# Nine row maxima of a later stage's first batch moved into rounds 5 to 7 of an attention pipeline, and four copies moved from VectorE to ScalarE

## The chip, the core and the metric

One core of a Trainium2 chip runs the whole program in one launch. The metric is the time of one execution on the device in microseconds. The kernel before took 646.08 us, the median of three runs (645.41 to 647.04).

## The reference

Four residual blocks over x (8 batches, 256 tokens, width 128), each gated by a tanh. They are a cross attention onto 1601 context tokens, a ternary linear layer on quantised tokens, a cross attention with 16 heads of width 8 and a mask, and a mixture of 8 experts.

```python
x = x + tanh(g_xattn[0]) * L0_xattn(layernorm(x), ctx, W, b)       # softmax(q ctx^T) ctx
x = x + tanh(g_ffn[0])   * L0_ffn(layernorm(x), packed, scale, b)  # x quantised per token to 8 bits, weights -1, 0, 1
x = x + tanh(g_xattn[1]) * L1_xattn(layernorm(x), ctx, ctx, mask)  # 16 heads; scores where the mask is set become -1e9
x = x + tanh(g_ffn[1])   * L1_ffn(layernorm(x), router, w0, w1, wo) # top 2 of 8 experts
```

In these inputs the mask is set for the first 1201 context tokens at least, so that only the last 400 keys (`TAIL`) can carry weight. The kernel works on these 400 and checks this at run time by a flag.

## The kernel before

There are three stages. The first (to about 176 us) runs the first attention and the ternary layer as a pipeline of rounds over 8 batches (B = 8). The second (from about 213 to about 400 us) is the second attention, head by head. The third is the mixture of experts. The order of work on each engine is written out by hand; engines meet by semaphores.

In round b, TensorE computes the scores of the first 128 queries of batch b (`scores(b, 0)`, L1524), then transposes and multiplies the probabilities of batch b-1 (`transposes`, L1545; `product`, L1560, 13 tiles of keys), in between the quantised tokens of batch b-2 (`quantised_T`, L1576; `linear`, L1582), then the scores of the other 128 queries (`scores(b, 1)`), transposes, those of O (`back_O`, L1569), the tokens of b-2 (`tokens_c`, L1590), their queries (L1596), and the keys and values of batch b (L1600, L1605). VectorE takes the row maxima (`maximum`, L1017), without which ScalarE can't take the exponential (L783); it also does the statistics and the quantisation (`quantise`, L1053 to L1067), copies the transposed quantised tokens (`drain_xq`, L1072) and the transposed tokens (`drain_xnC`, L1106). GpSimd computes the reciprocal deviations (L604, L610) and splits keys and queries into bf16 parts (L614 to L617), which SyncE stores to DRAM (L418, L424). Banks TA and TB of PSUM hold the transposes; banks 0 to 3 hold the scores.

The second attention needs for every batch 32 row maxima (16 heads, 2 tiles of queries), each a matmul of 400 columns into a bank of a ring (`scores2`, L1695) and a reduction on VectorE (`maximum2`, L1231). These are called units here. The operands `qaug` and `kaug` are loaded from DRAM by `load_aug`, 12 DMAs for a batch, 6 for each half (L447, L449, L451). A unit of a new half waits for all 6. The 32 units of batch 0 and 10 of batch 1 are done behind round 7 (`Ramp`), through banks 0 to 2: 19 of the 32 are placed between the last steps of batches 6 and 7, the other 13 in one row at the end. Then `maxT` (L1703) transposes the maxima, VectorE splits them (L1237 to L1241), and SyncE loads them (L458).

SyncE's order around the change is: `round_(4, 0)`, `round_(5, 1)`, a wait for `consts2_ready` to be 6 (two memsets of keys, two blankings of queries, two of values, the last at the end of GpSimd's round 4, L597 and L598), then the 24 DMAs of `load_aug` for batches 0 and 1, then `round_(6, ...)`. A wait stops everything behind it on its engine.

Of the kernel before, what the change touches and what calls it, by code (L numbers as in the profile page):

```python
# [42 lines left out]
def build(nc, x, ctx_tiles, ctx_cols, mask, mask_head, mask_tail, w_first, w_rest, packed, we, out):  # L43
# [7 lines left out]
    QT = S // 128  # L51
# [30 lines left out]
    EARLY = PER_STEP * (H - MAX_STEP)  # L82
    UNITS = [[(0, u) if u < QT * H else (1, u - QT * H) for u in
# [3 lines left out]
    with stack:  # L87
# [103 lines left out]
        nm = [two.take([128, QT * H]) for p in range(2)]  # L191
# [167 lines left out]
        class Ramp:  # L359
# [9 lines left out]
            def bank(self, k):  # L369
                return bank[k % 3] if k < QT * H else bank[k % 2]  # L370

            def behind(self, k):
                return 2 if k < QT * H else 1
# [28 lines left out]
        def _(sp):  # L402
# [69 lines left out]
            with sp.Fori(2, B // 2 - 1) as i:  # L472
                for p in range(2):
                    round_(2 * i + p, p, True, True, True, True, True)
            sp.wait_ge(maskrow_saved, 16)
            sp.wait_ge(consts2_ready, 6)
            for p in range(2):
                sp.wait_ge(k_saved[p], 48)
                sp.wait_ge(q_saved[p], 48)
                load_aug(p, p, 0)  # L480
                load_aug(p, p, 1)
# [278 lines left out]
        def _(act):  # L760
# [82 lines left out]
            for b in range(B - 1, B + 3):  # L843
                round_(b, b % 2)
# [127 lines left out]
        def _(dve):  # L972
# [186 lines left out]

            def round_(b, p):  # L1160
# [12 lines left out]
                if prev2:  # L1173
                    drain_xq(b - 2)
                if known and b == 1:
                    dve.wait_ge(rstd_ready, 2)
                if nxt and not (known and b == 0):
                    normalise(b + 1)
                if known and b == 1:
                    for step in range(4):  # L1180
                        check(step)
                if prev2:
                    linear(b - 2)
                    moments_c(b - 2)
                if prev2:
                    normalise_c(b - 2)
                if nxt:
                    drain_xnT(b + 1)
                if known and b == B - 1:
                    set_flag()  # L1190
                if cur and not (known and b == 0):
                    maximum(b, 1)
                if known and b == 0:
                    dve.wait_ge(rest_loaded, 16)
                if cur:
                    drain_rest(b, 0, b, 1)
                if prev2:
                    drain_xnC(b - 2)
                if prev:
                    gate(b - 1)  # L1200
                    residual1(b - 1)
                if known and b == 2:
                    count_masks()
                if prev:
                    moments(b - 1)
                if cur:
                    values(b)
                if known and b == 0:
# [10 lines left out]
            for b in range(3):  # L1219
                round_(b, b % 2)  # L1220
            for i in order.loop(1, B // 2 - 1, 32):
                round_(2 * i + 1, 1)
                round_(2 * i + 2, 0)
            round_(B - 1, 1)

            fast = Tally(dve, dve_fast)
            def maximum2(ring, p, u):
                n, k = ring.take()
                dve.wait_ge(ring_filled, n + 1)
                at = H * (u // 2 % QT) + 2 * (u // 4) + u % 2  # L1230
                nc.vector.tensor_reduce(nm[p][:, at:at + 1], ring.bank(k)[:, 0:TAIL], AX.X, ALU.max, negate=True).then_inc(ring_drained, 1)  # L1231
# [11 lines left out]
            ramp = Ramp()  # L1243

            def units(n):
                for _ in range(n):
                    maximum2(ramp, 0, ramp.k)

            drain_rest(B - 1, 1, B, 0)
            units(3)  # L1250
            drain_xq(B - 2)
            units(1)
# [8 lines left out]
            drain_xnC(B - 2)  # L1261
            units(2)
            quantise(B - 1)
            units(1)
            drain_xq(B - 1)
            units(2)
# [4 lines left out]
            units(2)  # L1271
            drain_xnC(B - 1)
            units(QT * H - 17)
# [226 lines left out]
        def _(pe):  # L1500
# [114 lines left out]

            def round_(b, p):
# [11 lines left out]
                if prev:  # L1628
                    product(b - 1, 1 - p, 0, 9)
                if prev2:  # L1630
                    quantised_T(b - 2)
                if prev:
                    product(b - 1, 1 - p, 9, 12)
                if prev2:
                    linear(b - 2)
                if prev:
                    product(b - 1, 1 - p, 12, KT)
                if cur:
                    scores(b, 1, p)
# [4 lines left out]
                if known and b == B - 1:  # L1644
                    pe.wait_ge(bad_ready, 1)
                    pe.wait_ge(y_read, B - 2)
                    nc.tensor.matmul(M_ps[0:1, 0:3], ones_col[:, :], bad[:, :], start=True, stop=True).then_inc(bad_filled, 1)
                if cur:
# [26 lines left out]
            for b in range(3):  # L1675
                round_(b, b % 2)
            with pe.Fori(1, B // 2 - 1) as i:
                round_(2 * i + 1, 1)
                round_(2 * i + 2, 0)
            round_(B - 1, 1)  # L1680

            def claim(ring):

                n, k = ring.take()
                behind = ring.behind(k)
                if not (isinstance(n, int) and n <= behind):
                    pe.wait_ge(ring_drained, n - behind)
                return ring.bank(k)

            def scores2(ring, n, p, u):  # L1690

                if u % H == 0:
                    pe.wait_ge(aug_loaded[u // H][p], half(n, p, 96, 96))
                pair, q, r = u // 4, u // 2 % QT, u % 2
                nc.tensor.matmul(claim(ring)[:, 0:TAIL], qaug[p][0:RN, pair, r, 128 * q:128 * q + 128],  # L1695
                                 kaug[p][0:RN, pair, :], start=True, stop=True).then_inc(ring_filled, 1)
# [34 lines left out]
            ramp = Ramp()  # L1731

            def units(n):
                for _ in range(n):
                    scores2(ramp, 0, 0, ramp.k)

# [12 lines left out]
            units(1)  # L1749
# [5 lines left out]
            units(2)  # L1755
# [367 lines left out]
```

## Time and profile before

| | us |
|---|---|
| median of three runs | 646.08 |
| the profiled execution | 644.54 |
| its span, first to last instruction | 642.8 |
| busy: TensorE | 555.0 |
| busy: VectorE | 403.4 |
| busy: ScalarE | 260.5 |
| busy: GpSimd | 141.3 |
| mean granted TensorE clock | 0.941 |

Times of the trace count from the start of the span. The profiled execution lies 1.5 us below the median. Busy time is summed over stages with different limits, so it does not say which engine sets the time of a given stretch; the chain that ended last does.

### The profile page before, as it was taken

How to read it: one execution, taken by the hardware profiler on the slowest of the kernel's cores; microseconds unless marked ns; L12 is line 12 of the kernel's file. 1: busy time of each engine (PE TensorE's matmuls, PEld its weight loads, DVE VectorE, ACT ScalarE, POOL GpSimd, SP SyncE). 2: the span in 40 equal slices, each digit the busy share in tenths (PEclk: the TensorE clock that was granted, in tenths of full speed). 3: DMA queues.
4: the chain of work that ended last, by engine and by line, in shares of the span. 5: the costliest groups of instructions: out<-in, count | busy, mean ns of one | idle time of the engine just before them, and what ended most of it. 6: DMA issues, size and time to landing. Idle time of an engine off the chain costs nothing.

```text
span 642.8 us, 9397 instructions
## 1 busy us (share of the span) xinstructions
PE 555.0 (86%) x2970; PEld 276.3 (43%) x2970; DVE 403.4 (63%) x915; ACT 260.5 (41%) x389; POOL 141.3 (22%) x213
## 2 busy tenths in 40 slices
PE   7799989999865799998999999982277999999987
PEld 2466647666531233343333333331144444444456
DVE  3797768797789887877777776212886323222233
ACT  1353234344400176576666666760044222222211
POOL 5723415644233201111120211213021000000031
PEclk9799989999995599999999999995599999999999
DMA  8524234456110011111111110300000022222002
GB/s 320 237 98 142 91 107 139 128 165 191 42 64 25 28 33 35 50 51 34 34 33 33 48 45 5 141 2 0 0 0 0 1 77 91 97 81 69 0 1 65
DMA packets 31011, 45.03 MB, mean 70 GB/s; under 512 B 3064, under 2 KB 27264, under 8 KB 29824
## 3 DMA queue, kind: packets, MB, share of 16 engines
q1 hardware_dynamic: 30256, 40.76, 19.9%
q10 hardware_dynamic: 720, 3.83, 1.4%
q8 instruction: 19, 0.31, 0.2%
q14 instruction: 16, 0.13, 0.1%
HBM read 35.26 MB, written 9.12 MB: 69 GB/s over the span
## 4 chain that ended last, share of the span: by engine, by line
PE 45%; issue 24%; DVE 20%; DMA 3%; ACT 3%; POOL 2%; SPq 2%; DVEq 0%; POOLq 0%; ACTq 0%
PE PS L1855 8%; PE PS L1840 7%; PE PS L1695 6%; PE PS L1524 5%; PE PS L1560 4%; DVE low L1231 3%; PE PS L1545 2%; PE PS L2023 2%; DMA high<-mask_rows 2%; PE PS L1865 1%; DVE nmax L1017 1%; ACT low L774 1%; DVE high L1446 1%; PE PS L1938 1%; PE PS L1605 1%
## 5 line engine op out<-in xcount | busy, mean ns | idle before, releaser
L1231 DVE TENSOR_REDUCE low<-PS 128x1 f32<-128x400 f32 x256 | 140.9, 570 | 28.7 <-PE PS L1695 25.3
L900 ACT ACTIVATE high<-PS 100x1024 f32<-100x1024 f32 x128 | 127.3, 1024 | 43.0 <-PE PS L1840 42.7
L1695 PE MATMUL PS<-high 125*128 125x400 bf16 x256 | 90.0, 360 | 20.1 <-DVE low L1231 18.3
L1855 PE MATMUL PS<-high 100*32 100x256 f32 x1024 | 81.0, 390 | 0.9 <-ACT low L890 0.6
L1840 PE MATMUL PS<-high 128*128 128x512 bf16 x256 | 77.8, 385 | 0.4 <-ACT high L900 0.2
L1466 DVE TENSOR_TENSOR high<-PS,high 128x512 f32<-128x512 f32 x40 | 27.7, 692 | 77.2 <-PE PS L1982 77.2
L1695 PEld LDWEIGHTS PS<-high 125*128 125x128 bf16 x256 | 25.8, 101 | 75.2 <-DVE low L1231 42.6
L1524 PE MATMUL PS<-low 128*128 128x512 f32 (+1 forms) x128 | 49.1, 528 | 3.5 <-ACT low L783 1.9
L945 ACT ACTIVATE high<-PS 128x512 f32<-128x512 f32 x40 | 23.9, 597 | 69.3 <-PE PS L1978 69.3
L1560 PE MATMUL PS<-low 128*128 128x256 f32 (+1 forms) x208 | 49.3, 384 | 0.0
L774 ACT ACTIVATE low<-PS 128x512 f32<-128x512 f32 x48 | 27.3, 596 | 37.7 <-PE PS L1545 37.7
L1978 PE MATMUL PS<-high,low 128*128 (+1 forms) x80 | 41.7, 602 | 1.1 <-ACT high L936 1.1
L1855 PEld LDWEIGHTS PS<-high 100*32 100x32 f32 x1024 | 20.9, 108 | 48.6 <-issue 41.7
L1982 PE MATMUL PS<-high,low 128*128 (+1 forms) x80 | 40.9, 592 | 0.0
L1964 PE MATMUL PS<-high,low 128*128 128x512 f32 x80 | 40.8, 592 | 0.0
L1560 PEld LDWEIGHTS PS<-low 128*128 128x128 f32 (+1 forms) x208 | 37.9, 190 | 4.4
L783 ACT ACTIVATE low<-PS,nmax 128x1601 f32<-128x1601 f32 x16 | 25.5, 1592 | 35.2 <-DVE nmax L1017 35.2
L749 POOL TENSOR_TENSOR high<-low,zero 128x512 f32<-128x512 f32 x8 | 8.2, 1038 | 134.9 <-ACT low L955 129.7
L1524 PEld LDWEIGHTS PS<-low 128*128 128x128 f32 x128 | 23.8, 194 | 30.4 <-issue 25.8
L1545 PE MATMUL PS<-ident,low 128*128 128x128 f32 (+1 forms) x208 | 32.3, 291 | 3.2 <-ACT low L774 0.9
L1938 PE MATMUL PS<-high 128*128 128x512 f32 x32 | 17.5, 675 | 16.9 <-DVE high L1447 16.9
L1017 DVE TENSOR_REDUCE nmax<-PS 128x1 f32<-128x1601 f32 (+1 forms) x16 | 29.1, 1816 | 4.8 <-PE PS L1524 4.4
(217 smaller groups left out, 739.4 us busy)
## 6 DMA issues: line engine op xcount, KB each, us to landing
low<-in_experts_dram SPq DMA_DIRECT2D x8, 1080.0 KB, 5.0
low<-in_ctx_tiles_dram SPq DMA_DIRECT2D x8, 832.0 KB, 5.1
low<-in_ctx_cols_dram SPq DMA_DIRECT2D x8, 800.5 KB, 4.5
high<-k_parts SPq DMA_DIRECT2D x32, 150.0 KB
high<-q_parts SPq DMA_DIRECT2D x32, 96.0 KB
high<-in_mask_head_dram ACTq DMA_DIRECT2D x1, 2400.0 KB, 12.2
k_parts<-high SPq DMA_DIRECT2D x8, 300.0 KB, 2.4
k_parts<-high SPq DMA_DIRECT2D x8, 200.0 KB, 2.6
```

The lines of the kernel that those rows point to most:

```text
L900: nc.scalar.activation(probs8[0:TP, h % 8, :], ST[h % 2][0:TP, :], ACT.Exp).then_inc(P_ready, 1)
L1017: nc.vector.tensor_reduce(nmax[:, ds(u, 1)], src, AX.X, ALU.max, negate=True).then_inc(max_done, 1)
L1231: nc.vector.tensor_reduce(nm[p][:, at:at + 1], ring.bank(k)[:, 0:TAIL], AX.X, ALU.max, negate=True).then_inc(ring_drained, 1)
L1524: last = nc.tensor.matmul(dst[:, lo:hi], projT[p][:, 128 * q:128 * q + 128], ctxT[p][:, lo:hi], start=True, stop=True)
L1545: last = nc.tensor.transpose(bank_[0:rows, 128 * n:128 * n + 128], prob[q][:, 128 * t:128 * t + rows], ident[:, :])
L1560: last = nc.tensor.matmul(O_ps[:, 0:S], ctxN[p][0:rows, t, :], probT[0:rows, t, :], start=t == 0, stop=t == KT - 1)
L1695: nc.tensor.matmul(claim(ring)[:, 0:TAIL], qaug[p][0:RN, pair, r, 128 * q:128 * q + 128], kaug[p][0:RN, pair, :], start=True, stop=True).t ...
L1840: last = nc.tensor.matmul(ST[h % 2][:, 2 * S * n:2 * S * n + 2 * S], kflat[p][:, key:key + LW], qaug[p][:, pair, :, :].rearrange("p r s -> ...
L1855: last = nc.tensor.matmul(PV[32 * j:32 * j + 32, :], vaug[p][:, t, h, :], probs8[0:TP, slot, at:at + S], start=t == 0, stop=t == 3)
L1964: nc.tensor.matmul(bank[4 + p], wexp[p][:, at:at + 128], hid[k], start=c == 0, stop=False).then_inc(hid_used, 1)
L1978: nc.tensor.matmul(bank[k], wexp[p][:, 128 * c:128 * c + 128], rhs, start=True, stop=True).then_inc(a_filled, 1)
L1982: nc.tensor.matmul(bank[2 + k], wexp[p][:, at:at + 128], rhs, start=True, stop=True).then_inc(b_filled, 1)
```

## The change

Rounds 5, 6 and 7 get three units of batch 0 each. Their matmuls write to TA, TB and again TA at points where these banks are free, and VectorE reduces them at two points of its round. The ring's claims and waits follow. TensorE waits for these maxima before it uses TA again. For this, the loops over rounds 3 to 6 are written out on TensorE and VectorE, the maxima get a buffer of their own (`nm`), and SyncE issues `load_aug` of batch 0 after round 4 and that of batch 1 after round 5. Behind round 7 there are 12 units between the steps and 11 in the row at the end. The copies `drain_xq` and `drain_xnC` of batches 6 and 7 run on ScalarE. The last products of TensorE behind round 7 are no longer cut by single units.

```diff
@@ build @@
+    FIRST_AHEAD, PER_ROUND = 5, 3
+    AHEAD = PER_ROUND * (B - FIRST_AHEAD)
-        nm = [two.take([128, QT * H]) for p in range(2)]
+        nm = [sb(f"nm{p}", [128, QT * H]) for p in range(2)]
@@ Ramp @@
             def bank(self, k):
-                return bank[k % 3] if k < QT * H else bank[k % 2]
+                return (TA, TB, TA)[k % 3] if k < AHEAD else bank[k % 3] if k < QT * H else bank[k % 2]
             def behind(self, k):
-                return 2 if k < QT * H else 1
+                return (0, 2, 1)[k % 3] if k < AHEAD else 2 if k < QT * H else 1
@@ SyncE @@
-            with sp.Fori(2, B // 2 - 1) as i:
-                for p in range(2):
-                    round_(2 * i + p, p, True, True, True, True, True)
+            round_(4, 0, True, True, True, True, True)
             sp.wait_ge(maskrow_saved, 16)
             sp.wait_ge(consts2_ready, 6)
-            for p in range(2):
-                sp.wait_ge(k_saved[p], 48)
-                sp.wait_ge(q_saved[p], 48)
-                load_aug(p, p, 0)
-                load_aug(p, p, 1)
+            sp.wait_ge(k_saved[0], 48)
+            sp.wait_ge(q_saved[0], 48)
+            load_aug(0, 0, 0)
+            load_aug(0, 0, 1)
+            round_(5, 1, True, True, True, True, True)
+            sp.wait_ge(k_saved[1], 48)
+            sp.wait_ge(q_saved[1], 48)
+            load_aug(1, 1, 0)
+            load_aug(1, 1, 1)
@@ ScalarE, behind the loop over rounds 3 to 6 @@
-            for b in range(B - 1, B + 3):
-                round_(b, b % 2)
+            round_(B - 1, 1)
+            queries(B - 3)
+            drain_probs(B - 1, 1, B, 0)
+            drain_xq(B - 2)
+            drain_O(B - 1)
+            drain_xnC(B - 2)
+            queries(B - 2)
+            drain_xq(B - 1)
+            drain_xnC(B - 1)
+            queries(B - 1)
@@ VectorE, round_ @@
+                ahead(b, 1)
                 if prev2:
                     linear(b - 2)
                     moments_c(b - 2)
+                ahead(b, 2)
                 if prev2:
                     normalise_c(b - 2)
@@ VectorE, behind round 7 @@
             drain_rest(B - 1, 1, B, 0)
             units(3)
-            drain_xq(B - 2)
-            units(1)
             linear(B - 2)
             moments_c(B - 2)
             units(2)
             normalise_c(B - 2)
             gate(B - 1)
             residual1(B - 1)
             moments(B - 1)
             units(2)
-            drain_xnC(B - 2)
-            units(2)
             quantise(B - 1)
-            units(1)
-            drain_xq(B - 1)
-            units(2)
+            units(3)
             linear(B - 1)
             moments_c(B - 1)
             units(2)
             normalise_c(B - 1)
-            units(2)
-            drain_xnC(B - 1)
-            units(QT * H - 17)
+            units(QT * H - AHEAD - 12)
@@ TensorE, new and round_ @@
+            def ahead(b, n):
+                if b >= FIRST_AHEAD:
+                    if n == 0:
+                        free_A(b, 2)
+                    if n == 1:
+                        free_B(b, 3)
+                    units(1)
                 if prev:
                     product(b - 1, 1 - p, 0, 9)
+                ahead(b, 0)
                 if prev2:
                     quantised_T(b - 2)
                 if prev:
                     product(b - 1, 1 - p, 9, 12)
                 if prev2:
                     linear(b - 2)
+                ahead(b, 1)
                 if prev:
                     product(b - 1, 1 - p, 12, KT)
+                ahead(b, 2)
                 if cur:
                     scores(b, 1, p)
...
+                if b >= FIRST_AHEAD:
+                    pe.wait_ge(ring_drained, ramp.k)
                 if cur:
                     transposes(b, 0, b, 1, 0, 2)
@@ TensorE, behind round 7 @@
-            units(2)
-            product(B - 1, 1, 0, 3)
-            units(1)
-            product(B - 1, 1, 3, 6)
-            units(1)
-            product(B - 1, 1, 6, 9)
+            units(3)
+            product(B - 1, 1, 0, 9)
             quantised_T(B - 2)
             product(B - 1, 1, 9, 12)
             linear(B - 2)
-            units(1)
             product(B - 1, 1, 12, KT)
             units(2)
             back_O(B - 1)
             units(2)
             tokens_c(B - 2)
-            units(2)
             queries(B - 2)
             units(2)
             quantised_T(B - 1)
             units(1)
             linear(B - 1)
-            units(3)
+            units(2)
             tokens_c(B - 1)
-            units(2)
             queries(B - 1)
-            units(QT * H - 19)
+            units(QT * H - AHEAD - 12)
```

## Rows read from the trace of the kernel before

**Rows 1.** The page, busy us of each engine

```profile
PE 555.0 (86%) x2970; PEld 276.3 (43%) x2970; DVE 403.4 (63%) x915; ACT 260.5 (41%) x389; POOL 141.3 (22%) x213
```

**Rows 2.** The chain, 100 to 235 us: start, us, what

```profile
161.23 1.82 DVE nmax L1017
...
180.60 0.77 DVE high L1067
...
206.28 6.36 DVE low L1231 x13
...
212.78 0.60 PE PS L1703 x2
```

**Rows 3.** Timeline, end of round 4, GpSimd and SyncE

```profile
118.62 1.80 POOL L597 MEMSET high<- 100x2048 f32 x1
118.70 1.45 SPq L418 DMA_DIRECT2D k_parts<-high  x3
120.48 0.20 POOL L598 MEMSET high<- 100x64 f32 x1
```

**Rows 4.** Timeline, SyncE's DMAs in rounds 5 and 6

```profile
137.98 1.46 SPq L418 DMA_DIRECT2D k_parts<-high  x3
139.83 0.36 SPq L447 DMA_DIRECT2D high<-q_parts  x1
...
142.51 0.61 SPq L451 DMA_DIRECT2D high<-mask_rows  x1
...
153.19 0.43 SPq L412 DMA_DIRECT2D low<-in_ctx_tiles_dram  x1
```

**Rows 5.** The chain, 228 to 240 us; then issue to landing of L458

```profile
228.35 0.17 PE PS L1695
...
233.84 2.60 DMA high<-mask_rows
...
DMA to landing us min/median/max: 1.8/1.8/3.5
```

**Rows 6.** Timelines of rounds 3, 5, 6 and 7, with the idle time before

```profile
84.38 4.71 PE L1524 MATMUL PS<-low 128*128 128x512 f32 x8 [0.74 <-ACT low L783]
...
122.57 0.28 PE L1576 MATMUL PS<-identb,high 128*128 128x128 bf16 x2
124.35 0.61 DVE L1078 SCALAR_TENSOR_TENSOR high<-PS,dscale,rest_sb 128x128 f32<-128x128 f32 x2 [0.53 <-PE PS L1582]
127.60 0.60 DVE L1100 TENSOR_SCALAR high<-x_sb,mvC,rstdC 128x128 f32 x2 [1.18 <-POOL rstdC L610]
144.73 3.02 PE L1524 MATMUL PS<-low 128*128 128x512 f32 x8 [0.65 <-ACT low L783]
154.46 1.89 DVE L1053 SCALAR_TENSOR_TENSOR high<-high,mvB,rstdB 128x128 f32<-128x128 f32 x2 [0.48 <-POOL rstdB L604]
164.81 3.01 PE L1524 MATMUL PS<-low 128*128 128x512 f32 x8 [0.51 <-ACT low L783]
```

**Rows 7.** Windows: us, TensorE busy (x), granted clock, DMA share, GB/s

```profile
86.00:87.00 1.00, 1.00 (x3) 0.50 0.74 226
...
181.00:182.00 1.00, 0.00 (x0) 1.00 0.07 23
```

**Rows 8.** Timeline of the drain behind round 7

```profile
182.12 0.34 PE L1695 MATMUL PS<-high 125*128 125x400 bf16 x1 [2.78 <-DVE low L1231]
185.37 0.61 DVE L1078 SCALAR_TENSOR_TENSOR high<-PS,dscale,rest_sb 128x128 f32<-128x128 f32 x2 [0.69 <-PE PS L1582]
188.47 0.60 DVE L1100 TENSOR_SCALAR high<-x_sb,mvC,rstdC 128x128 f32<-128x128 f32 x2 [0.23 <-POOL rstdC L610]
193.01 0.60 DVE L1053 SCALAR_TENSOR_TENSOR high<-high,mvB,rstdB 128x128 f32<-128x128 f32 x2
197.56 0.42 DVE L1067 TENSOR_TENSOR high<-high,qconst 128x256 bf16<-128x256 f32 x1
202.74 0.60 DVE L1100 TENSOR_SCALAR high<-x_sb,mvC,rstdC 128x128 f32<-128x128 f32 x2 [0.23 <-POOL rstdC L610]
```

More of the change, by code:

```diff
@@ L842, in _, with drain_xq, drain_xnC @@
                 round_(2 * i + 2, 0)
-            for b in range(B - 1, B + 3):
-                round_(b, b % 2)
+            def drain_xq(b):
+                act.wait_ge(xqT_filled, b + 1)
+                nc.scalar.activation(xqT[:, :], Mb[:, 0:S], ACT.Copy).then_inc(xqT_ready, 1)
+            def drain_xnC(b):
+                act.wait_ge(TA_filled, fills_A(b + 2, 4) + 1)
+                nc.scalar.activation(xnCT, TA[:, 0:S], ACT.Copy).then_inc(TA_drained, 1)
+            round_(B - 1, 1)
[8 more added lines that the diff above has]
+            queries(B - 1)
             def drain_aoT(n):
@@ L1158, in set_flag, with maximum2, units @@
                 nc.vector.tensor_scalar(flag[:, :], badsum[:, :], 0.0, None, ALU.is_gt).then_inc(flag_ready, 1)
+            fast = Tally(dve, dve_fast)
+            def maximum2(ring, p, u):
+                n, k = ring.take()
+                dve.wait_ge(ring_filled, n + 1)
+                at = H * (u // 2 % QT) + 2 * (u // 4) + u % 2
+                nc.vector.tensor_reduce(nm[p][:, at:at + 1], ring.bank(k)[:, 0:TAIL], AX.X, ALU.max, negate=True).then_inc(ring_drained, 1)
+            ramp = Ramp()
+            def units(n):
+                for _ in range(n):
+                    maximum2(ramp, 0, ramp.k)
+            def ahead(b, n):
+                if b >= FIRST_AHEAD:
+                    units(n)
             def round_(b, p):
@@ L1218, in _ @@
             drain_xnT(0)
-            for b in range(3):
+            for b in range(B):
                 round_(b, b % 2)
[L1221 to L1231, printed above, removed]
             def split_max(n, p):
@@ L1241, in split_max @@
                 nc.vector.tensor_tensor(nmpart[p][:, 2, :], nmres, nmpart[p][:, 1, :], ALU.subtract).then_inc(nm_ready, 1)
[L1243 to L1247, printed above, removed]
             drain_rest(B - 1, 1, B, 0)
             units(3)
-            drain_xq(B - 2)
-            units(1)
             linear(B - 2)
@@ L1614, in count_masks, with claim, scores2, units @@
                 last.then_inc(cnt_filled, 1)
+            def claim(ring):
+                n, k = ring.take()
+                behind = ring.behind(k)
+                if not (isinstance(n, int) and n <= behind):
+                    pe.wait_ge(ring_drained, n - behind)
+                return ring.bank(k)
+            def scores2(ring, n, p, u):
+                if u % H == 0:
+                    pe.wait_ge(aug_loaded[u // H][p], half(n, p, 96, 96))
+                pair, q, r = u // 4, u // 2 % QT, u % 2
+                nc.tensor.matmul(claim(ring)[:, 0:TAIL], qaug[p][0:RN, pair, r, 128 * q:128 * q + 128],
+                                 kaug[p][0:RN, pair, :], start=True, stop=True).then_inc(ring_filled, 1)
+            ramp = Ramp()
+            def units(n):
+                for _ in range(n):
+                    scores2(ramp, 0, 0, ramp.k)
+            def ahead(b, n):
+                if b >= FIRST_AHEAD:
[4 more added lines that the diff above has]
+                    units(1)
             def round_(b, p):
@@ L1647, in round_ @@
                     nc.tensor.matmul(M_ps[0:1, 0:3], ones_col[:, :], bad[:, :], start=True, stop=True).then_inc(bad_filled, 1)
+                if b >= FIRST_AHEAD:
+                    pe.wait_ge(ring_drained, ramp.k)
                 if cur:
@@ L1674, in _ @@
             project(0)
-            for b in range(3):
+            for b in range(B):
                 round_(b, b % 2)
[L1677 to L1696, printed above, removed]
             def maxT(n, p, units):
@@ L1729, in logits3 @@
                 last.then_inc(post_filled, 1)
[L1731 to L1735, printed above, removed]
             queries(B - 3)
```

## Prediction

> **What bounds the kernel now.** I read the page first, then the chain that ended last for 100 to 235 us, then the timeline of that stretch engine by engine, then the clock in windows of one microsecond. The page says that TensorE is busy for 86% of the span, but that is a mean over stages [rows 1]. The change touches two of them: rounds 5 to 7 of the first stage (about 113 to 176 us) and the drain behind round 7 (176 to 213 us).
>
> In round 5 the chain is TensorE's alone, product after score, with no idle time before its pieces (122.57) [rows 6]. In rounds 6 and 7 it goes through VectorE: the scores of the second half wait for an exponential [rows 6], that waits for the maximum of L1017 (the chain's piece at 161.23), and that for VectorE to finish the quantisation of the batch before [rows 2]. In the drain the chain is VectorE nearly throughout: quantisation ends at 181.37, and from there small steps of batches 6 and 7 alternate with row maxima (L1231) until 13 of them stand in one row from 206.28 to 212.63, after which TensorE transposes (L1703) [rows 2]. So each maximum that is taken out of the drain is worth at most its VectorE time, about 0.5 us, and only where no latency takes its place.
>
> **The change, part by part.**
>
> *Nine maxima in rounds 5 to 7, cost on TensorE.* Each is one matmul of 400 columns and one reduction of 0.57 us. Between other matmuls such a unit advances the chain by 0.17 us [rows 5]. In round 5 TensorE streams with no gap at the three places (product, quantised transposes, product, scores) [rows 6], so three units cost 3 x 0.17 = 0.5 us. In rounds 6 and 7 the scores behind the units wait 0.65 and 0.51 us for the exponential anyway [rows 6], which hides them: 0.1 us each for the last of the three, which follows a handshake with VectorE, 0.2 in all. If that cover went, it would be 0.5 each.
>
> *The same nine on VectorE.* The first falls in front of `linear(b-2)`, where VectorE idled 0.53 us in round 5. The other two fall behind `moments_c`, where VectorE waited 1.18 us for GpSimd's rstdC [rows 6]; two maxima are 1.04 us. So `normalise_c` and the maximum of L1017 start at most some 0.3 us later relative to the round, and TensorE has moved by 0.5. In rounds 6 and 7 the wait of 1.16 to 1.18 us exists too. I take 0; without that cover it would be up to 1.6 us a round, because L1017 feeds the exponential on which the next scores wait. The new wait on `ring_drained` ahead of the transposes meets a count reached at about the same time: 0, up to 0.3.
>
> *The operands of the first unit.* This is the large term. The unit of round 5 first waits for `aug_loaded[0][0]` to reach 96, six DMAs of `load_aug(0, 0, 0)`. SyncE now issues these after round 4, and may only begin when `consts2_ready` is 6, the second blanking of the values on GpSimd, which ends at 120.68; its own save of the keys ends at 120.15 [rows 3]. In the kernel before, the first of the six is issued 0.39 us after the keys' save and the sixth begins 2.68 us after the first [rows 4]. So here: first issue 120.8, sixth 123.5. A mask row takes 2.60 us from issue to its landing, and the unit of the ring that needs it starts at once [rows 5]. That makes 126.1. TensorE is ready for the unit when the ninth product tile is streamed, 122.57, where the quantised transposes stood [rows 6]. It stalls 126.1 - 122.6 = 3.5 us. Queued behind it in order are the quantised transposes, the rest of the product, `linear` and the second scores; for those wait VectorE (tokens of batches 3 and 6), ScalarE (O, exponentials) and, through SP's wait on `O_filled`, the next tiles. VectorE, whose quantisation later bounds round 6, depends on the same product through `back_O`, so nothing downstream absorbs the stall. Bounds: 2.7 us with a landing of 1.8, 4.4 with one of 3.5, the shortest and longest of the loads of maxima [rows 5].
>
> *The clock after the stall.* In round 3 TensorE had worked for about 1 us of the 3.4 before its second scores at 84.38; the granted clock then fell to 0.5 (1.2 GHz) from about 85.7 to 88.9, and eight score matmuls took 4.71 us in place of 3.01 [rows 6, 7], a loss of 1.7 us. In the drain a gap of 2.78 us ahead of the unit at 182.12 left the clock at 1.00 [rows 7, 8]. A stall of 3.5 us is longer than both gaps; I take a fall, at 1.4 us, since part of the low stretch may lie in the stall; bounds 0 and 1.7. The Trainium skill (TensorE: Matmul & The Clock Gate, "The HAM clock gate") says that the default state is the half clock and that activity releases it. By that rule a stalled round 5 returns slow; if the fall is escaped, as at 182, the sum is 1.4 us lower. Both are among the cases below.
>
> *The later stream of DMAs.* SP issues 12 now at 120.8 to 127.5 and 12 after the keys of batch 5, where it issued 24 in one run that pushed the tiles of batch 7 to 153.19 [rows 4]. `O_filled` for round 5 comes at about 129, so the tiles of batch 6 are not late; those of batch 7 go out earlier, and nobody waited for them. 0. Unrolled rounds on TensorE and VectorE: the second scores, with a similar wait ahead, took 3.02 us inside the loop (round 6) and 3.01 outside it (round 7) [rows 6]: 0. The buffer `nm` of its own: 0.
>
> *The drain.* Units between the steps fall from 19 to 12, the row at the end from 13 to 11, and the four copies (two of 0.29, two of 0.42 us on VectorE) go to ScalarE, idle there, at 0.38 to 0.47 us. I replay it with the durations of [rows 8]. Quantised tokens of batch 6 are there at 181.4. TensorE has no ring stall left, transposes at 181.55, ScalarE copies until 182.4, `linear(6)` is in PSUM at 183.5 (before: VectorE at 185.37). Statistics end 1.94 later, 185.45; two maxima hide the 1.16 us of rstdC, normalised 187.2 (before 189.07). Gate, residual, statistics of batch 7: 189.0; rstdB 1.2 us later, 190.2, when `quantise(7)` starts (before 193.01, because of two maxima, a copy and two more). That one took 4.97 us to 197.98; now GpSimd's split of the queries of batch 6 meets its first step, which took 1.89 instead of 0.60 us where splits ran beside it [rows 6]. I take 5.4, ends 195.6 (before 197.98). Copy, `linear(7)` 197.2, normalised 200.9 (before 203.34). Then tokens, copy and queries stand in TensorE's order before the last row: the first maximum came 2.94 us after normalisation before, I take 3.0: 203.9. Eleven at 0.49 are 5.4: 209.3 against 212.63, a gain of 3.3 us. So of 9 x 0.5 + 1.4 = 6.0 us removed from VectorE about half comes back, the rest turns into latency. Bounds: 2.3 (a second contended step) and 6.0 (all of it).
>
> *Sum*, against the profiled execution: +0.5 +0.2 +3.5 +1.4 - 3.3 = +2.3 us, 644.54 to 646.8. The chain's other pieces are left as they are. That execution is 1.5 us under the median of the three runs, 646.08; on the median the sum is 648.4.
>
> **Rivals.**
> *Stalled, but the clock holds.* For it: the gap ahead of 182.12 [rows 8]. Against it: round 3. +0.9, 647.0.
> *The operands are in time* (the other side). The six DMAs would have to land by 122.6, so be issued from 117.4, 3.4 us before GpSimd's blanking is done; or landing and issue overlap more than in [rows 4, 5]. Then +0.7 - 3.3 = -2.6, 643.5, faster. It decides from there: any stall under 2.6 us with the clock held makes the change a gain. Against it: the issue times are SP's own rows.
> *The drain gives all that VectorE loses,* 6.0, with stall and clock as forecast: -0.4, 645.7. Against it: idle between normalisation and the last row stays.
> *More is lost*: landing late, cover of rounds 6 and 7 gone, or a second fall of the clock: +4.5, 650.6.
>
> **How the numbers follow.** Forecast (stall and fall) 0.45, its own range 647.2 to 649.6; clock holds 0.20; operands in time 0.12; drain gives all 0.10; more lost 0.13. The range takes the others in up to just above the fastest: 644.2 to 650.4. A measurement of this kernel tells about 0.3%, 1.9 us, from no change: slower is 648.0 and over, faster 644.1 and under. Slower: most of the forecast (0.34) and the worst (0.13), 0.47. Faster: operands in time with a bit of the full drain, 0.16. Within: the rest, 0.37.
>
> **What would show it.** After: a wait of some 3.5 us of TensorE ahead of the first unit of round 5, ended by a mask row's DMA; a granted clock of 0.5 for some us behind it; rounds 6 and 7 with the same length as before; no gap of 2.78 us at the drain's start; 11 maxima in the last row, and the transposes of L1703 about 3.3 us nearer to the end of `quantise(6)`. The forecast is wrong if that wait is missing or if the row of 11 starts without the 3 us of idle VectorE ahead of it.

## The result, and the profile after

The changed kernel takes 651.45 us, the median of four runs (651.13 to 651.97), against 645.75 us of the kernel before on the same chip. The ratio is 1.0086, with a 95% interval of 1.0069 to 1.0104: 5.7 us slower, outside the range that was given. Beside the later experiments it was timed again: 650.39 against 646.11, ratio 1.0086 (1.0061 to 1.0110).

The profiled execution took 651.13 us, its span is 649.4. First the chain that ended last, of the changed kernel: start, us, what. L1538 are the scores, L1087 is the last step of a quantisation, L1185 are the maxima, L1732 the transposes of the maxima, L601 is the blanking of the values.

```profile
119.76 1.75 POOL high L601
...
124.53 2.43 DMA high<-mask_rows
...
131.45 2.75 PE PS L1538 x8
...
151.26 3.02 PE PS L1538 x8
...
171.29 2.96 PE PS L1538 x8
...
187.05 0.79 DVE high L1087
...
208.58 5.40 DVE nm L1185 x11
...
214.12 0.60 PE PS L1732 x2
...
222.07 3.24 issue
```

A blanking on GpSimd and a DMA of a mask row now stand on the chain in round 5, and the last line is a new one: 3.24 us in which TensorE waits for nothing that the profile shows (0.40 in the kernel before). The chain counts it from the end of the last maximum, the bracket in a timeline from TensorE's own last matmul. It stands ahead of the eleventh unit behind the transposes of the maxima, and the timelines show that unit in the kernel before and in the changed one:

```profile
220.67 0.52 PE L1695 MATMUL PS<-high 125*128 125x400 bf16 x1 [0.54 <-DVE low L1231]
```

```profile
225.31 0.51 PE L1643 MATMUL PS<-high 125*128 125x400 bf16 x1 [3.87 <-issue]
```

With the starts of the same work in the timelines the span can be cut alike in both kernels. The cuts are the second scores of rounds 3, 4, 5 and 7, the first transpose of the maxima, the first scores of the second attention. (What lies ahead of the first cut takes 84.4 us before and 84.3 in the changed kernel.)

| stretch, us | before | changed | changed, 2nd profile | forecast of the difference |
|---|---|---|---|---|
| round 3 to round 4 | 21.0 | 22.3 | 19.3 | 0 |
| round 4 to round 5 | 19.3 | 24.7 | 24.6 | +5.4 |
| round 5 to round 7 | 40.2 | 40.0 | 39.9 | +0.2 |
| drain, to the maxima's transposes | 48.0 | 42.9 | 42.8 | -3.3 |
| entry of the second attention | 8.2 | 11.5 | 11.9 | 0 |
| the rest | 421.8 | 423.8 | 423.5 | 0 |

Round 5, the timeline of the changed kernel; the bracket is the idle time before, and what ended it. L449 and L453 are two of the DMAs of `load_aug`, L1643 is a unit, L1596 is `linear`:

```profile
121.84 0.36 SPq L449 DMA_DIRECT2D high<-q_parts  x1
124.53 0.62 SPq L453 DMA_DIRECT2D high<-mask_rows  x1
127.09 0.33 PE L1643 MATMUL PS<-high 125*128 125x400 bf16 x1 [3.20 <-DMA high<-mask_rows]
129.64 0.42 PE L1596 MATMUL PS<-ternT,high 128*128 128x128 bf16 x2
131.29 2.91 PE L1538 MATMUL PS<-low 128*128 128x512 f32 x8
```

SyncE's first DMA follows the end of the blanking, the sixth begins 2.7 us later, and the first unit (L1643) has waited 3.20 us for it. Behind it the clock is low. These are windows of the changed kernel: us, busy time of TensorE, of its weight loads, of VectorE, ScalarE and GpSimd, granted clock, DMA share, GB/s.

```profile
122.00:126.00 4.00, 1.89 (x9) 1.33 (x7) 1.40 (x2) 1.69 (x2) 2.30 (x4) 1.00 0.63 172
126.00:130.00 4.00, 2.91 (x12) 2.23 (x13) 1.28 (x4) 0.00 (x0) 0.00 (x0) 0.72 0.46 129
130.00:134.00 4.00, 4.00 (x13) 2.19 (x12) 3.36 (x13) 0.38 (x1) 0.90 (x2) 0.85 0.43 93
```

The drain, timeline of the changed kernel, to be read against [rows 8]:

```profile
187.88 0.28 PE L1590 MATMUL PS<-identb,high 128*128 128x128 bf16 x2 [0.83 <-DVE high L1087]
189.67 0.61 DVE L1098 SCALAR_TENSOR_TENSOR high<-PS,dscale,rest_sb 128x128 f32<-128x128 f32 x2 [0.20 <-PE PS L1596]
192.78 0.60 DVE L1120 TENSOR_SCALAR high<-x_sb,mvC,rstdC 128x128 f32<-128x128 f32 x2 [0.23 <-POOL rstdC L614]
196.32 1.37 DVE L1073 SCALAR_TENSOR_TENSOR high<-high,mvB,rstdB 128x128 f32<-128x128 f32 x2 [0.21 <-POOL rstdB L608]
200.28 0.42 DVE L1087 TENSOR_TENSOR high<-high,qconst 128x256 bf16<-128x256 f32 x1
205.17 0.61 DVE L1120 TENSOR_SCALAR high<-x_sb,mvC,rstdC 128x128 f32<-128x128 f32 x2 [0.23 <-POOL rstdC L614]
208.58 1.54 DVE L1185 TENSOR_REDUCE nm<-PS 128x1 f32<-128x400 f32 x3 [2.81 <-PE PS L1643]
```

The gap of 2.78 us of [rows 8] is gone, and the row of 11 starts behind 2.81 us of idle VectorE, as foreseen.

### The profile page after: what moved, and what is told of

Same layout as the page of the kernel before. It is cut to its first block, busy times and chain, and to the rows that moved or that the text cites. A ratio compares the mean times of both kernels' runs of the same rounds, so it can differ in the third digit from the quotient of the medians.

```text
span 649.4 us, 9240 instructions
## 1 busy us (share of the span) xinstructions
PE 557.8 (86%) x2970; PEld 278.7 (43%) x2970; DVE 400.4 (62%) x911; ACT 262.2 (40%) x393; POOL 141.4 (22%) x213
## 4 chain that ended last, share of the span: by engine, by line
PE 47%; issue 24%; DVE 20%; POOL 3%; ACT 2%; SPq 2%; DMA 2%; DVEq 0%; POOLq 0%; ACTq 0%
PE PS L1871 9%; PE PS L1856 7%; PE PS L1643 6%; PE PS L1538 5%; PE PS L1574 3%; DVE nm L1185 3%; PE PS L2039 2%; PE PS L1559 2%; DVE nmax L1037 2%; DMA high<-mask_rows 2%; PE PS L1881 1%; PE PS L1720 1%; DVE high L1073 1%; ACT low L778 1%; DVE high L1460 1%
## 5 line engine op out<-in xcount | busy, mean ns | idle before, releaser
L1185 DVE TENSOR_REDUCE nm<-PS 128x1 f32<-128x400 f32 x256 | 141.0, 570 | 35.3 <-PE PS L1643 32.0
L1643 PE MATMUL PS<-high 125*128 125x400 bf16 x256 | 89.8, 360 | 20.9 <-DVE nm L1185 11.8
L1643 PEld LDWEIGHTS PS<-high 125*128 125x128 bf16 x256 | 25.8, 101 | 74.2 <-DVE nm L1185 35.0
L1538 PE MATMUL PS<-low 128*128 128x512 f32 (+1 forms) x128 | 50.1, 537 | 2.0 <-ACT low L787 0.7
L1871 PEld LDWEIGHTS PS<-high 100*32 100x32 f32 x1024 | 20.9, 108 | 48.6 <-issue 41.7
L1538 PEld LDWEIGHTS PS<-low 128*128 128x128 f32 x128 | 24.3, 198 | 29.8 <-issue 25.7
L1037 DVE TENSOR_REDUCE nmax<-PS 128x1 f32<-128x1601 f32 x16 | 29.0, 1815 | 4.4 <-PE PS L1538 4.4
```

Of the source, the lines that this page charges most:

```text
L1037: nc.vector.tensor_reduce(nmax[:, ds(u, 1)], src, AX.X, ALU.max, negate=True).then_inc(max_done, 1)
L1538: last = nc.tensor.matmul(dst[:, lo:hi], projT[p][:, 128 * q:128 * q + 128], ctxT[p][:, lo:hi], start=True, stop=True)
L1871: last = nc.tensor.matmul(PV[32 * j:32 * j + 32, :], vaug[p][:, t, h, :], probs8[0:TP, slot, at:at + S], start=t == 0, stop=t == 3)
```

## The experiments

Each median stands beside that of the kernel before from the same chip. On the chips that timed e1 to e11 single runs scatter more than on the first (the kernel before: 642.0 to 648.6), and they order by the mean granted clock: a line through 28 runs of the kernel before falls by 0.4 us for each 0.001 of clock. So the stretches of the profiles carry most of what follows.

| kernel | round 4 to 5 | drain | entry | median | before |
|---|---|---|---|---|---|
| e1 operands early | 20.0 | 42.8 | 11.4 | 645.48 | 645.64 |
| e2 loops written out | 19.2 | 47.9 | 11.4 | 650.94 | 645.64 |
| e3 copies only | 19.3 | 48.7 | 8.2 | 644.22 | 645.64 |
| e4 work in the stall | 23.2 | 42.9 | 8.1 | 646.18 | 645.64 |
| e5 changed + 8 small | 24.6 | 42.8 | 8.8 | 647.19 | 646.11 |
| e6, e11 both mends | 20.1, 20.1 | 42.9, 42.8 | 8.6, 8.7 | 645.73, 643.09 | 646.11, 645.58 |
| e7 copies on VectorE | 25.4 | 44.7 | 12.0 | 650.84 | 646.11 |
| e9 six units | 19.2 | 44.4 | 11.6 | 645.83 | 645.58 |
| e10 written out + 8 small | 19.2 | 49.5 | 11.9 | 649.99 | 645.58 |
| e12 written out + 16 | 19.2 | 49.7 | 11.2 | 652.41 (one run) | 644.00 |
| e13 written out + 24 | 19.2 | 48.6 | 8.2 | 645.91 (one run) | 644.00 |
| e14 changed + 4 | 25.4 | 42.9 | 8.3 | 646.66 (one run) | 644.00 |
| e15 before + 8 | 19.3 | 49.7 | 8.2 | 647.12 (one run) | 644.00 |

**e1, the operands a round earlier.** In SyncE's order and in GpSimd's:

```diff
...
+            sp.wait_ge(k_saved[0], 48)
+            sp.wait_ge(q_saved[0], 48)
+            load_aug(0, 0, 0)
+            load_aug(0, 0, 1)
             round_(4, 0, True, True, True, True, True)
...
-            sp.wait_ge(k_saved[0], 48)
-            sp.wait_ge(q_saved[0], 48)
-            load_aug(0, 0, 0)
-            load_aug(0, 0, 1)
             round_(5, 1, True, True, True, True, True)
...
-                if b in (3, 4):
-                    blank_values(b - 3)
+                    blank_values(0)
+                    blank_values(1)
```

> The changed kernel, with the operands of the first maxima loaded a round earlier: SyncE issues the 12 DMAs of batch 0 ahead of its round 4, and GpSimd blanks both values buffers at the end of its round 3, so that the wait for the sixth blanking ends near 104 us. Everything else is as changed. Theory A (the stall of 3.2 us behind the mask row's DMA and the half clock behind it are what round 5 lost): second scores of round 5 follow those of round 4 at 19.6 to 19.8 us instead of 24.6, no wait of TensorE on a mask row, and the time falls by 4.9 us from 651.4 to 646.5. Theory B (the loss comes from the loops written out, or from the units themselves, and the stall only took up time that was lost anyway): less than 2 us comes back, 649.5 or more.

Round 5 took 20.0 us, in place of 24.7. No mask row ends a wait any more; the unit stands in the stream:

```profile
120.66 1.89 PE L1574 MATMUL PS<-low 128*128 128x256 f32 x8
122.39 0.34 PE L1643 MATMUL PS<-high 125*128 125x400 bf16 x1
122.56 0.28 PE L1590 MATMUL PS<-identb,high 128*128 128x128 bf16 x2
```

The median fell by some 4 to 6 us against the changed kernel, each measured from the kernel before on its own chip. The stretch missed its expectation by 0.2 us; 0.8 remain over the kernel before, for three units. Theory A stands.

**e2, the loops written out alone.** In the kernel before, on TensorE and, with `order.loop` for `pe.Fori`, on VectorE:

```diff
-            for b in range(3):
+            for b in range(B):
                 round_(b, b % 2)
-            with pe.Fori(1, B // 2 - 1) as i:
-                round_(2 * i + 1, 1)
-                round_(2 * i + 2, 0)
-            round_(B - 1, 1)
```

> The kernel before, with only the loops over rounds 3 to 6 written out on TensorE and VectorE; all units, copies and loads stay where they were. The traces differ by 1.2 us in round 3, by 2.8 us at the entry of the second attention (TensorE idle for 3.24 us with nothing to wait for, 0.4 before) and by 1.7 us in the last stage (half clock). Theory A (the entry's idle time is the fetch of code that the longer program brings, and the other two are the clock's own chance): this kernel shows the 3.2 us at the entry and takes 646 + 2.8 = 648.5 to 649, with nothing changed in rounds 5 to 7 or the drain. Theory B (the entry's idle time comes from the shifted work, not from the code's length): 645.5 to 646.5, with 0.4 us at the entry.

The wait at the entry is there, 11.4 us, with no unit moved. So it needs none of the moved work. The median, 5.3 us above the kernel before, misses theory A's 648.5 to 649, and the ratio, 1.0083 (1.0049 to 1.0118), is larger than the 3.2 us explain. Its runs also had a lower mean granted clock, 0.9355 against 0.940. Read at 0.939, the lines through both sets of runs give 649.3 and 646.1 us, which is the 3.2 of the entry.

**e3, the copies alone.** In the kernel before, on ScalarE; the four calls leave VectorE's drain:

```diff
-            for b in range(B - 1, B + 3):
-                round_(b, b % 2)
+            round_(B - 1, 1)
+            queries(B - 3)
+            drain_probs(B - 1, 1, B, 0)
+            drain_xq(B - 2)
+            drain_O(B - 1)
+            drain_xnC(B - 2)
+            queries(B - 2)
+            drain_xq(B - 1)
+            drain_xnC(B - 1)
+            queries(B - 1)
```

> The kernel before, with only the four copies of the tokens of batches 6 and 7 moved from VectorE to ScalarE; 19 and 13 units as before. Theory A (the drain is VectorE's row of work, so a copy off it is worth its own time): the four are 1.4 us, the transposes of the maxima move from 212.8 to about 211.6 and the time falls by 1.0 to 1.4 us. Theory B (the copies stand where VectorE waits anyway, and the whole gain of 5.1 us in the drain comes from the seven units taken out and the ring's stall gone): 0 to 0.4 us.

The drain took 48.7 us, which looks like theory B. But this profile caught half clock behind the gap of the ring, from 182 us: two transposes of the quantised tokens took 0.42 instead of 0.28 us, and the six product matmuls behind them 2.41 instead of 1.51 of the kernel before.

```profile
182.70 0.42 PE L1588 MATMUL PS<-identb,high 128*128 128x128 bf16 x2
182.91 2.41 PE L1572 MATMUL PS<-low 128*128 128x256 f32 x6
```

So it can't be set against the 48.0 us of the kernel before. It can be set against e10, e12 and e15 below, which kept the copies on VectorE and lost the clock at the same place to the same depth (0.64 to 0.65 over 4 us behind the gap, e3 0.66): 49.5 to 49.7 us. That is 0.8 to 1.0 us more, of which their small matmuls can hold 0.2 to 0.4 (24 of them make e13's drain 0.6 us longer than e2's, with the clock at 1.00 behind the gap in both). So the copies alone were worth some 0.6 to 0.8 us, between the theories. The median of 644.22, ratio 0.9984 (0.9963 to 1.0004), does not decide it. In the changed kernel they are worth more, as e7 shows.

**e4, work in the stall.**

```diff
+                        if b == FIRST_AHEAD:
+                            for _ in range(4):
+                                nc.tensor.matmul(TA[:, :], ident[:, :], rest_sb[:, 0:512], start=True, stop=True)
```

> The changed kernel with four matmuls of 512 columns more, written to the free bank TA in round 5 just ahead of the first unit, about 3 us of work on TensorE in the time in which it waits for the mask row. They add nothing to the result. Theory A (of the 5.4 us of round 5, 1.7 are the half clock that followed the stall): the clock stays at 1.00, the second scores of round 5 follow those of round 4 at 22.9 instead of 24.6 us, and the time falls by 1.7 us to 649.7. Theory B (the clock costs nothing here, because VectorE sets the round after the stall): no change, 651.4, or up to 0.5 us more if the extra matmuls outlast the wait.

Windows of this kernel, to be read against the changed kernel's rows of the same time above:

```profile
126.00:130.00 4.00, 4.00 (x18) 2.31 (x17) 1.29 (x4) 0.15 (x2) 0.00 (x0) 1.00 0.63 161
130.00:134.00 4.00, 4.00 (x20) 2.41 (x18) 3.44 (x14) 0.38 (x1) 0.91 (x2) 1.00 0.62 143
```

The clock stays at 1.00, and round 5 takes 23.2 us instead of 24.7: the half clock had cost 1.6 us. The median, 646.18, fell by more than that, because the wait at the entry had gone as well (8.1 us). Neither theory had foreseen this, and it gave the next one.

**e5, the code shifted.** Eight matmuls of 8 columns behind the ninth product tile of the drain, in TensorE's wait of 0.83 us.

```diff
             product(B - 1, 1, 0, 9)
+            for _ in range(8):
+                nc.tensor.matmul(TA[:, 0:8], identb[:, :], identb[:, 0:8], start=True, stop=True)
             quantised_T(B - 2)
```

> The changed kernel with eight bf16 matmuls of 8 columns more on TensorE, written to the free bank TA behind the ninth product tile of the drain, where TensorE waits 0.83 us for the quantised tokens anyway. They add nothing to the result and next to no time; what they change is where every later instruction of TensorE lies in its program, by as many instructions as the four matmuls of the run before had (16). From the transposes of the maxima to the first transposed scores it took 8.2 us before, 11.5 with the change, 11.4 with the loops written out alone, but 8.1 with four extra matmuls in round 5. Theory A (TensorE waits for code at the entry of the second attention, and whether it does hangs on the place of that entry in the program): 8.2 us here, and the time falls by 3.3 us. Theory B (the extra matmuls of round 5 helped by another way, the clock or the time at which the entry was reached): 11.5 us again, no change in the time.

8.8 us, the drain unchanged, the median 3.2 us below that of the changed kernel on the same chip. Theory A.

**e6 and e11, both mends.** (The edits of e1 and e5 together.)

> Both mends together: the operands of batch 0 loaded ahead of SyncE's round 4 with both values buffers blanked in GpSimd's round 3, and the eight small matmuls in the drain. Theory A (stall with its half clock 4.9 us, wait at the entry 3.3, drain -5.1, units in rounds 5 to 7 about 0.7): segments of 19.3 to 20.0 (second scores of round 4 to those of round 5), 42.9 (round 7 to the transposes of the maxima) and 8.2 us (to the first transposed scores); the profiled span near 640 and the median 4 us below the kernel before. Theory B (the two mends do not add, as the wait at the entry comes back in another place): a median within 2 us of the kernel before.

> The kernel with both mends once more: operands of batch 0 ahead of round 4, eight small matmuls in the drain. Its first profile had the segments foreseen (20.1, 42.9, 8.6 us), but a median only 0.4 us under the kernel before, where the segments alone give 4 us. Theory A (the rest was the clock's chance, half clock in round 3 and in the last stage of more of its runs than of the kernel before): another sample comes out 2 to 4 us under the kernel before, and its own runs order by their mean granted clock. Theory B (the written out loops cost something in every run that the segments do not show): 0 to 1 us under it again, with runs slower than those of the kernel before at the same mean clock.

Both profiles have the stretches foreseen, to 0.5 us at the entry. The second has a span of 638.6 us, the shortest of all. The ratios are 0.9973 (0.9947 to 1.0000) and 0.9981 (0.9952 to 1.0010): at best a small gain, not the 4 us. (By the medians e11 lies 2.5 us under the kernel before, inside the 2 to 4 of its theory A, and e6 0.4.) Lines through the runs on each chip, read at a mean clock of 0.939, give 642.4 and 642.6 us against 646.2 for the kernel before, but the mean clock of the kernel with both mends is lower (0.935 and 0.937 against 0.940), and that takes back a part. Theory A holds for the stretches; that the runs have as high a clock as those of the kernel before does not.

**e7, the copies back on VectorE.** The changed kernel with these four taken from ScalarE, and put back on VectorE, each behind its wait (these four added lines are not shown):

```diff
-            drain_xq(B - 2)
...
-            drain_xnC(B - 2)
...
-            drain_xq(B - 1)
-            drain_xnC(B - 1)
```

> The changed kernel with the four copies of the drain back on VectorE, each right behind its wait, the units as changed. With the copies moved alone the drain took 48.7 us against 48.0, so they gained nothing there. Theory A (the gain of 5.1 us belongs to the units alone; the copies stand in VectorE's latency): the drain takes 42.9 to 43.3 us. Theory B (with fewer units the copies come to count, 1.4 us of VectorE): 44.0 to 44.4 us.

The drain takes 44.7 us, even more than theory B gave: the copies on ScalarE are worth 1.8 us in the changed kernel. Of these 0.6 are no copying: in e7 GpSimd's splits meet later steps of `quantise(7)`, which takes 4.97 us again, as in the kernel before, in place of 4.4. At its end VectorE copies between TensorE's two steps, and the row of 11 starts later:

```profile
204.92 0.60 DVE L1116 TENSOR_SCALAR high<-x_sb,mvC,rstdC 128x128 f32<-128x128 f32 x2 [0.23 <-POOL rstdC L614]
206.30 0.42 DVE L1122 COPY high<-PS 128x256 f32<-128x256 f32 x1 [0.78 <-PE PS L1604]
208.38 5.39 DVE L1181 TENSOR_REDUCE nm<-PS 128x1 f32<-128x400 f32 x11 [1.65 <-PE PS L1643]
```

**e8, the changed kernel again** (the second profile of the first table).

> The changed kernel once more, beside the others on this chip, whose times scatter more from run to run than the first ones. Expected by both theories: segments as in its first profile (24.8 in round 5, or 23.2 should the clock hold; 42.9 in the drain; 11.5 at the entry) and a median 5 to 6 us above the kernel before.

As expected in the stretches, 24.6, 42.8 and 11.9 us. The medians lie 4.3 us apart, under the 5 to 6 expected; the ratio, 1.0086, says 5.6.

**e9, six units.**

```diff
-    FIRST_AHEAD, PER_ROUND = 5, 3
+    FIRST_AHEAD, PER_ROUND = 6, 3
```

> The changed kernel with the first three of the nine units left out of round 5: six units in rounds 6 and 7, and 14 in the row at the end of the drain. The operands are loaded as in the changed kernel, a whole round ahead of their first use now. Theory A (round 5 pays for the operands alone; each unit left in the row costs 0.49 us): second scores of round 4 to those of round 5 at 19.2 us as in the kernel before, no wait on a mask row, 40.0 us to those of round 7, the drain at 42.9 + 1.5 = 44.4 us; with the entry at either 8.2 or 11.5 us. Theory B (any round that takes units pays for them): rounds 6 and 7 longer than 40.2 us by 0.5 us or more.

Round 5 is back at 19.2 us, rounds 6 and 7 at 40.0, the drain at 44.4: theory A to a tenth, a unit left in the row costs 0.5 us. Rounds 6 and 7 do hide theirs. The median equals that of the kernel before; the entry's 3.4 us eat the gain of the drain.

**e10 and e12 to e15, where the entry lies.** (The loops of e2 with 8, 16 and 24 of e5's small matmuls; the changed kernel with 4; the kernel before with 8. The last four had one run each.)

> The kernel before with the loops over rounds 3 to 6 written out on TensorE and VectorE, and with the eight small matmuls in the drain. Theory A (the wait at the entry hangs on the entry's place in TensorE's program and on nothing that the change does): 8.2 to 8.9 us from the transposes of the maxima to the first transposed scores, where the loops written out alone took 11.4, and a median 3 us below that kernel's 650.9, so about 647.5. Theory B: 11.4 us again.

> The kernel before with its loops written out on TensorE and VectorE, and 16 of the small matmuls in the drain instead of 8 (or none). Theory A (the wait at the entry hangs on where the entry lies in TensorE's program, within some block of code): none and 8 gave 11.4 and 11.9 us from the transposes of the maxima to the first transposed scores; somewhere up to 24 it falls to 8.2 to 8.9. Theory B (written out loops bring the wait, wherever the entry lies): 11.4 to 12.0 here and with 24.

> As the run before, with 24 small matmuls in the drain. Theory A: 8.2 to 8.9 us here or with 16. Theory B: 11.4 to 12.0 with both.

> The changed kernel with 4 of the small matmuls in the drain instead of 8 (8.8 us at the entry) or none (11.5 and 11.9). Theory A: either value, as the edge lies between 0 and 8; it says on which side 4 is. Theory B (any extra matmul there ends the wait, by another way than the place of the code): 8.8 us.

> The kernel before, its loops as loops, with 8 small matmuls in the drain. Theory A (place): 8.2 to 8.9, or 11.4 to 12.0 if the 16 instructions carry the entry over an edge. Theory B (the wait belongs to the written out loops): 8.2 to 8.9. In both the drain stays at 48.0 to 48.3 us, which shows what the small matmuls cost by themselves.

e10 was a miss: 11.9 us. With 16 it was 11.2, with 24 it was 8.2. These are the first unit behind the branch in e12, and then in e13, each in its own timeline:

```profile
227.39 0.51 PE L1687 MATMUL PS<-high 125*128 125x400 bf16 x1 [3.55 <-issue]
```

```profile
220.67 0.52 PE L1687 MATMUL PS<-high 125*128 125x400 bf16 x1 [0.56 <-DVE low L1227]
```

The two kernels differ by eight small matmuls in the drain and by nothing else. In the changed kernel 4 were enough (8.3). So written out loops do not bring the wait as such, and extra matmuls as such do not end it (e10, e12). What the runs show is that it goes with TensorE's program: the changed kernel, e1, e7 and e8 have the same instructions on TensorE and took 11.4 to 12.0 us at the entry; e5, e6 and e11 have the same eight matmuls more and took 8.6 to 8.8. The profiles of e10 and e12 to e15 are one each. That it is the place of the code fits all of them, as a theory. The wait has no releaser and stands where TensorE branches over the other arm of its `If`, which points to the way in which instructions reach the engine; the trace does not name the cause, and no run here shows it more closely.

e15 held a miss of another kind: its drain took 49.7 us, not 48.0 to 48.3, behind the ring's gap as in e3. Its window there (us, TensorE busy, clock, DMA share, GB/s):

```profile
182.00:186.00 4.00, 4.00 (x24) 0.65 0.01 1
```

## Why the prediction was wrong

**The stall of round 5** was right: its place, its releaser, the queue behind it, and nearly its size, 3.20 us for 3.5. GpSimd's blanking, six issues and one landing made it, as worked out. e1 took it away and e9 went round it.

**The half clock behind it** was right: 1.6 us (e4) for 1.4. The sum of round 5 was 5.4 and came out at 5.3 to 5.5 in the changed kernel's two profiles and in e5. In e7 and e14 it was 6.1 to 6.2, with half clock over more of the round: 0.63 and 0.52 in the windows 122 to 126 and 126 to 130 us, where the changed kernel has 1.00 and 0.72.

**Rounds 6 and 7** hid their units, on TensorE and on VectorE: 40.0 and 39.9 us against 40.2 before (forecast 0.2 more), and 40.0 in e9. The three units of round 5, without the stall, cost 0.8 us (e1) for the 0.5 forecast.

**The drain** was sized too low, a gain of 5.1 us for 3.3. `linear(6)` on VectorE came 1.8 us behind the end of the quantisation, for 2.1. The main error is `quantise(7)`: I took 5.4 us for it because GpSimd's split would meet its first step. It did, and the step took 1.37 us in place of 0.60. But the whole took 4.4 (196.32 to 200.70). The 4.97 of the kernel before, on which the 5.4 was built, already held the same splits beside later steps, which took 0.58, 0.51, 0.65 and 1.01 us there and 0.16, 0.42, 0.22 and 0.61 in the changed kernel. The split moved; it did not come on top. `quantise(7)` started 8.5 us after the end of `quantise(6)`, for 8.8, and the row of 11 started 7.9 after its own end, for 8.3. These three, 1.0, 0.3 and 0.4, make up the 1.8 but for a tenth. Of the whole gain, 1.8 are the copies' (e7). (The 6.0 us removed from VectorE, the upper bound, add up to 5.9.)

**The step that failed** is the one that set the written out rounds at nothing. Its check, that the scores take as long inside the loop as outside it, was true and beside the matter. The price is not paid in the rounds: it is the 3.3 us at the entry of the second attention (3.7 in the second profile), 50 us later, where I had looked for no change. The loops written out alone bring 3.2 of it (e2). The forecast had no rival for it. It is larger than the 1.8 us by which the drain was better than forecast.

**What stays open.** The stretches, as means of the two profiles, add up to +5.4 - 0.2 - 5.1 + 3.5 = 3.6 us. The medians say 5.7 on one chip and 4.3 on the other (the ratio 1.0086 says 5.6 on both). So either of the two, the entry or the 2.1 us that stay open on the first chip, would have left the time inside the range alone (649.4 with the entry); together they put it outside. The rest between the two first profiles is clock at places that the change doesn't touch. From round 3 to round 4 the changed kernel was 1.3 us longer. This stretch has three levels whatever the kernel, and the eight score matmuls at its start show them: 19.3 us with 3.01 for the matmuls in ten profiles, 21.0 with 4.71 in the kernel before and e13, 22.2 to 22.3 with 5.81 in the changed kernel, e4, e6, e10 and e12. The end of the program, from the first transposes of the outputs to the start of the last product, took 19.1 us in the kernel before and 20.8 in the changed one. These are windows of the kernel before and of the changed one there (us, TensorE busy, clock, DMA share, GB/s):

```profile
624.00:627.00 3.00, 3.00 (x19) 1.00 0.01 4
```

```profile
627.00:630.00 3.00, 3.00 (x11) 0.58 0.00 0
```

In all fifteen profiles of e1 to e15 this end took 20.6 to 21.5 us, those of e3 and e15 among them, which have neither moved units nor written out rounds. So the profile of the kernel before was favourable there, and this difference is not the change's. With these two left aside, the medians still hold 0.7 to 2.1 us over the stretches. e2 and e10 lie 5.3 and 4.4 us above the kernel before where their entry explains 3.2 to 3.7. This remainder goes with the clock: on the chips of e1 to e11 the runs of the kernel before have a mean granted clock of 0.940 and those of e3 0.939, while of the ten kernels with written out rounds nine have 0.932 to 0.937 (e4 has 0.939), those without the stall of round 5 among them (e1, e2, e6, e9, e10, e11). Whether the written out code lowers it, and by what, is not shown.

## What to carry to other kernels

When work is moved ahead of its operands' old due time, follow the operands back through the queue that issues them, to the last thing that this queue waits for; here a memset of another buffer, sharing one counting semaphore, set the time. Writing a loop out can be paid for far from the loop, at the next long branch, or not at all, so look for idle time without a releaser at the branches behind the code that moved. And with a clock that halves behind gaps, cut the span at the same work in both traces before believing a difference of 1% between two executions.

## What the runs showed of the hardware

TensorE lost 3.0 us at a branch (11.2 against 8.2 us for the entry, its row showing 3.55 us of idle time with no releaser), or lost nothing, for a difference of 8 small matmuls (16 instructions) in the code ahead of it (e12, e13, one profile each). Work of no use in a stall paid for itself: four f32 matmuls of 512 columns in the 3.2 us wait kept the clock at 1.00, which gave back 1.6 us (e4). The Trainium skill (TensorE: Matmul & The Clock Gate, "The HAM clock gate") says that activity releases the throttle, and e4 agrees with its 1.00 against 0.72. A gap of the ring of 2.78 us at the drain's start left the clock full in the kernel before, but at 0.65 in e15, so the same gap can go either way. GpSimd's four splits beside a quantisation on VectorE slowed different steps by when they came: the first pair of 128x128 steps took 1.37 us for 0.60 in the changed kernel, later ones 1.01 for 0.61 and 0.65 for 0.22 in the kernel before.
